# Attention with 4-bit weights on eight cores: every tile of probabilities transposed by DVE squares and SBUF-to-SBUF transfers, none by TensorE, and low parts shared by DVE and POOL

**Trace summary.** One profiled execution on the slowest core, in us unless ns is written; L12 is line 12 of the kernel. 1 busy time (PEld: TensorE's weight loads), 2 busy tenths in 40 slices (PEclk: granted clock), 3 DMA queues, 4 the chain that ended last, 5 costly groups with the idle time before them and its releaser, 6 DMA issues.

```text
span 347.4 us, 5505 instructions; the slowest of 8 cores (342.4 to 347.4 us)
## 1 busy us (share of the span) xinstructions
PE 312.1 (90%) x1742; PEld 246.3 (71%) x1742; DVE 252.3 (73%) x570; ACT 252.0 (73%) x556; POOL 225.4 (65%) x268
## 2 busy tenths in 40 slices
PE   5096899999899989998999999999999999898974
PEld 2065769765866779687967896788677878697953
DVE  3814798796949477787867896688668966977655
ACT  1179973749967678699749975998779776977732
POOL 2469867948783769558845996498829990793400
PEclk9679999999999989999999999999999999999999
DMA  7957650346715703562425542563255223343101
GB/s 198 267 175 149 165 113 2 87 107 149 164 46 115 182 2 112 153 161 62 122 63 151 151 123 68 146 153 108 67 144 167 87 77 93 74 122 98 32 0 62
DMA packets 47342, 39.23 MB, mean 113 GB/s; under 512 B 4560, under 2 KB 36944, under 8 KB 47312
## 3 DMA queue, kind: packets, MB, share of 16 engines
q1 hardware_dynamic: 47168, 38.70, 42.6%
q10 hardware_dynamic: 144, 0.17, 0.4%
HBM read 26.79 MB, written 0.52 MB: 79 GB/s over the span
## 4 chain that ended last, share of the span: by engine, by line
PE 53%; ACT 14%; DVE 9%; SPq 8%; DMA 6%; POOL 4%; issue 4%; ACTq 0%; DVEq 0%; POOLq 0%
PE ring L1378 20%; PE O_ps L1378 10%; PE ring L1383 10%; PE ring L1384 8%; SPq L763 4%; ACT ring L1050 4%; ACT ring L1055 4%; DMA rope_b<-in_mask 3%; PE ring L1535 3%; ACT probs L1010 3%; DMA moved<-probs 2%; SPq L739 2%; ACT PT_high L950 2%; PE ring L1505 1%; DVE Y L1320 1%
## 5 line engine op out<-in xcount | busy, mean ns | idle before, releaser
L1383 PE MATMUL ring<-xnT_high,W 128*128 128x256 f32 (+1 forms) x256 | 89.5, 366 | 10.2 <-ACT ring L1050 3.3
L849 POOL TENSOR_SCALAR W<-landed 128x512 fp32r<-128x512 int32 x80 | 49.5, 618 | 51.4 <-PE ring L1384 43.7
L1384 PE MATMUL ring<-xnT_low,W 128*128 128x256 f32 (+1 forms) x256 | 82.8, 338 | 0.0
L1055 ACT ACTIVATE ring<-ring,ratios 128x256 f32<-128x256 f32 x160 | 63.6, 457 | 6.7 <-PE ring L1384 6.5
L1050 ACT ACTIVATE ring<-ring,ratios 128x512 f32<-128x512 f32 x96 | 60.7, 708 | 10.4 <-PE ring L1384 9.6
L1383 PEld LDWEIGHTS ring<-xnT_high,W 128*128 128x128 f32 x256 | 48.1, 188 | 26.2 <-ACT ring L1050 11.7
L1261 DVE CUSTOM_DVE_ANT_0 probs<-ring,mask_row 128x128 f32<-128x128 f32 (+5 forms) x64 | 48.0, 754 | 23.7 <-PE ring L1378 23.3
L1010 ACT ACTIVATE probs<-probs,negmax 128x128 f32<-128x128 f32 (+5 forms) x64 | 49.8, 779 | 15.9 <-DVE negmax L1261 15.1
L867 POOL TENSOR_TENSOR rope_a<-rope_a,rope_b 128x512 f32<-128x512 f32 x32 | 41.1, 1285 | 21.8 <-DVE rope_b L1247 14.8
L1384 PEld LDWEIGHTS ring<-xnT_low,W 128*128 128x128 f32 x256 | 48.3, 189 | 2.9
L950 ACT ACTIVATE PT_high<-ring 128x512 fp32r<-128x512 f32 (+1 forms) x68 | 29.7, 481 | 22.7 <-PE ring L1535 22.7
(11 more groups left out here) (137 smaller groups left out, 653.4 us busy)
## 6 DMA issues: line engine op xcount, KB each, us to landing
landed<-in_qw_q SPq DMA_DIRECT2D x32, 256.0 KB, 3.8
landed<-in_qw_o SPq DMA_DIRECT2D x32, 256.0 KB, 3.4
moved<-probs SPq DMA_DIRECT2D x112, 64.0 KB, 2.3
R_sb<-rinv_rows SPq DMA_DIRECT2D x64, 64.0 KB, 2.1
probs<-in_x SPq DMA_DIRECT2D x4, 512.0 KB, 7.4
landed<-in_qw_k SPq DMA_DIRECT2D x8, 256.0 KB, 3.5
landed<-in_qw_v SPq DMA_DIRECT2D x8, 256.0 KB, 4.0
landed<-in_w_base_t SPq DMA_DIRECT2D x4, 256.0 KB, 3.5
```

The source lines that it names most:

```text
L849: nc.gpsimd.tensor_scalar(W[:, weight_slot(w), :], landed[:, m % LANDING, 0:HID], -ZERO, 1.0, ALU.add, ALU.mult).then_inc(weight_done, 1)
L1055: done = nc.scalar.activation(bank[:, two(n)], bank[:, two(n)], ACT.Copy, scale=by)
L1383: nc.tensor.matmul(dst, weights, high, start=first, stop=True, skip_group_check=True)
L1384: return nc.tensor.matmul(dst, weights, low, start=False, stop=True, skip_group_check=True)
```

**Timings so far.**

| | before |
|---|---|
| time, median of 3 (lowest to highest) | 349.1 us (347.11 to 358.7) |
| the profiled execution's own time; span of its slowest core | 349.16 us; 347.4 us |
| POOL W L849 waited for PE ring L1384, 20 to 300 us | 38.9 us |
| DVE `PT_low` L1140, low parts of the TensorE-turned tiles | 68 of them, 32.3 us |
| POOL `moved_low` L894, low parts of the moved tiles | 28 of them, 35.6 us |
| PE busy, 140 to 300 us | 38.87 + 39.59 + 39.28 + 39.58 of 160 us, clock 1.00 |
| DVE busy, the same stretch | 30.95 + 31.17 + 30.30 + 32.11 us |
| ACT busy, the same stretch | 31.50 + 31.31 + 33.14 + 33.59 us |
| DMA queue q1 | 38.70 MB, 42.6% of 16 engines' span |
| share of the chain that ended last | PE 53%, ACT 14%, DVE 9%, DMA 6% |

**Task.**

```python
# x: (2, 1024, 512) float32; 32 query heads, 8 key/value heads, head dim 128
def _dequant_matmul(x, qw, scales):                 # 4-bit weights, groups of 128
    w = (qw.astype(jnp.float32) - ZERO) * jnp.repeat(scales, GS, axis=0)
    return x @ w

xn = _layernorm(x)
q, k, v = (_dequant_matmul(xn, qw, s) for qw, s in ...)       # 32, 8 and 8 heads
q, k = _apply_rope(q, cos, sin), _apply_rope(k, cos, sin)
k, v = jnp.repeat(k, 4, axis=1), jnp.repeat(v, 4, axis=1)
scores = jnp.einsum('bhqd,bhkd->bhqk', q, k) / math.sqrt(HD)
scores = jnp.where(causal, scores, finfo.min)
attn = jax.nn.softmax(scores, axis=-1)
ctx = jnp.einsum('bhqk,bhkd->bhqd', attn, v)
out = x + _dequant_matmul(ctx, qw_o, scales_o) + ffn(xn)      # ffn: 512x512 linear and top-2 of 8 LoRA experts
```

**Patch.** Every tile of probabilities, in all eight units, now goes by the second way. DVE transposes the 32x32 squares of all eight rows over their whole length (`row(i)`), and the rows travel in three groups per unit (rows 0 to 3, 4 and 5, 6 and 7) of four transfers each, into `moved`, which now holds whole rows in the same layout. The TensorE transposes, their ring banks, and `PT_low` are gone; ACT makes the high part out of `moved` into `PT_high`, and the low part overwrites `moved` in place, made by DVE for even tiles of keys and by POOL for odd ones. A group of rows is moved only after the values of the unit before that read the same half of `moved`. Scores read the keys in runs of 32 contiguous elements, and the copy of the values permutes its tokens to match. The context comes out by head, so that the output projection reads it contiguously. The planner has new estimates and offsets, and the last unit is no longer a special case. The program's planning code is left out below.

```diff
--- before.py
+++ after.py
-BANKS, TURNS, LOWS, CONTEXTS, LANDING = 7, 3, 2, 4, 4
+BANKS, PARTS, LANDING = 7, 3, 4
 LIN = ("ar", "b", "base0", "base1", "base2", "base3")
-MOVED = 4
-MOVED_FIRST = (4, 5, 0, 6, 1, 7, 2, 3)
+FIRST_ROW, ROW_STEP, BLOCK = (0, 4), (3 * PIECE, 7 * PIECE), (13 * PIECE, 29 * PIECE)
+MOVES = ((0, 1, 2, 3), (4, 5), (6, 7))
+ON_POOL = 4
...
+def move_of(i):
+
+    return next(g for g, rows in enumerate(MOVES) if i in rows)
+
+
+def moves_of(c, j):
+
+    return [g for g, rows in enumerate(MOVES) if rows[0] // 4 == c and rows[-1] >= j]
+
+
+def pool_lows(c, j):
+
+    return j % 2 == 1
...
-        put("S", [("scores", u, i) for i in late_rows(u)], *when("scores1"))
-        put("T", [("turn", u, 0, j) for j in range(4)], *when("turn0"))
-        put("T", [("turn", u, 1, j) for j in range(moved_tiles(u), NT)], *when("turn1"))
-        put("V", [("values", u, 0, j) for j in value_tiles(u, 0)], *when("values0"))
-        put("V", [("values", u, 1, j) for j in value_tiles(u, 1)], *when("values1"))
+        put("S", [("scores", u, i) for i in range(4, NT)], *when("scores1"))
+        put("V", [("values", u, 0, j) for j in range(4)], *when("values0"))
+        put("V", [("values", u, 1, j) for j in range(NT)], *when("values1"))
...
-        prob_at = [P * i * (i + 1) // 2 for i in range(NT + 1)]
-        probs = sb("probs", [P, prob_at[NT]])
-        PT_high = sb("PT_high", [P, TURNS, HALF], f32r)
-        PT_low = sb("PT_low", [P, LOWS, HALF], f32r)
-        moved = sb("moved", [P, 16, MOVED, 32])
-        moved_high = sb("moved_high", [P, 2, HALF], f32r)
-        moved_low = sb("moved_low", [P, 2, HALF], f32r)
+        probs = sb("probs", [P, REP * sum(BLOCK)])
+        moved = sb("moved", [P, REP * sum(BLOCK)], f32r)
+        PT_high = sb("PT_high", [P, PARTS, HALF], f32r)
         ctx_f = sb("ctx_f", [P, HALF])
-        ctx_high = sb("ctx_high", [P, CONTEXTS, HALF], f32r)
-        ctx_low = sb("ctx_low", [P, CONTEXTS, HALF], f32r)
+        ctx_high = sb("ctx_high", [P, 3, HALF], f32r)
+        ctx_low = sb("ctx_low", [P, 3, HALF], f32r)
...
         def score_place(u, i):
             at = PLACES["scores", u, i][0] * HALF
+            if i >= 4:
+                at += HALF - (i + 1) * P // 2
             return ring[:, :, :].rearrange("p a b -> p (a b)")[:, at:at + (i + 1) * P]
 
-        def row_squares(i):
-
-            return probs[:, prob_at[i]:prob_at[i] + MOVED * P]
+        def blocks(ap, c):
+
+            return ap[:, c * REP * BLOCK[0]:REP * (BLOCK[0] + c * BLOCK[1])].rearrange("p (a n) -> p a n", a=REP)
+
+        def row(i):
+
+            at = (i - FIRST_ROW[i // 4]) * ROW_STEP[i // 4]
+            return blocks(probs, i // 4)[:, :, at:at + (i + 1) * PIECE]
+
+        def moved_rows(c, j):
+
+            keys, step = slice(j * PIECE, (j + 1) * PIECE), ROW_STEP[c]
+            if j == 4 * c + 3:
+                return blocks(moved, c)[:, :, 3 * step + j * PIECE:3 * step + (j + 1) * PIECE].unsqueeze(2)
+            return blocks(moved, c)[:, :, 0:4 * step].rearrange("p a (t n) -> p a t n", t=4)[:, :, max(0, j - 4 * c):, keys]
+
+        def of_tiles(ap, c, j):
+
+            return ap.rearrange("p (a t q) -> p a t q", a=REP, t=4)[:, :, max(0, j - 4 * c):, :]
+
+        def context_slot(u, c):
+
+            return 2 if c else u % 2
...
-            def move_row(u, i):
-
-                if seen.new(squared, square_at["square", u, i]):
-                    sp.wait_ge(squared, square_at["square", u, i])
+            def move_rows(u, g):
+                rows, c = MOVES[g], MOVES[g][0] // 4
+
+                need = max(square_at["square", u, i] for i in rows)
+                if seen.new(squared, need):
+                    sp.wait_ge(squared, need)
                 if u:
-                    if seen.new(moved_done, MOVED * u):
-                        sp.wait_ge(moved_done, MOVED * u)
-                for a in range(4):
-                    sp.dma_start(moved[:, 4 * (i - 4) + a, :, :].rearrange("p j q -> p (j q)"),
-                                 row_squares(i)[32 * a:32 * (a + 1), :].rearrange("p (b n) -> p b n", b=4)).then_inc(row_moved[i - 4], 16)
+                    if seen.new(valued, last_value[u - 1, c]):
+                        sp.wait_ge(valued, last_value[u - 1, c])
+                lo = (rows[0] - FIRST_ROW[c]) * ROW_STEP[c]
+                hi = (rows[-1] - FIRST_ROW[c]) * ROW_STEP[c] + (rows[-1] + 1) * PIECE
+                for a in range(REP):
+                    sp.dma_start(blocks(moved, c)[:, a, lo:hi].bitcast(f32),
+                                 blocks(probs, c)[32 * a:32 * (a + 1), :, lo:hi]).then_inc(rows_moved[g], 16)
...
-            def moved_tile_low(u, j):
-
-                if seen.new(moved_high_done, moved_at[u, j]):
-                    pool.wait_ge(moved_high_done, moved_at[u, j])
-                high, low = (ap[:, j % 2, :].rearrange("p (t q) -> p t q", t=16) for ap in (moved_high, moved_low))
-                nc.gpsimd.tensor_tensor(out=low, in0=moved[:, :, j, :], in1=high.bitcast(f32), op=ALU.subtract).then_inc(moved_done, 1)
+            def part_low(u, c, j):
+
+                if seen.new(part_high_done, part_at[u, c, j]):
+                    pool.wait_ge(part_high_done, part_at[u, c, j])
+                high, low = of_tiles(PT_high[:, slot_of[u, c, j] % PARTS, :], c, j), moved_rows(c, j)
+                nc.gpsimd.tensor_tensor(out=low, in0=low.bitcast(f32), in1=high.bitcast(f32), op=ALU.subtract).then_inc(pool_low_done, 1)
...
-                at = slice(prob_at[i], prob_at[i + 1])
-                nc.scalar.activation(probs[:, at], probs[:, at], ACT.Exp, bias=negmax[:, i:i + 1], scale=-1.0,
+                nc.scalar.activation(row(i), row(i), ACT.Exp, bias=negmax[:, i:i + 1], scale=-1.0,
                                      accum_out=sums[:, i:i + 1]).then_inc(exp_done, 1)
 
-            def moved_tile_high(u, j):
-
-                for n in range(4):
-                    if seen.new(row_moved[n], 64 * (u + 1)):
-                        act.wait_ge(row_moved[n], 64 * (u + 1))
-                if u or j >= 2:
-                    reader = ("values", u, 1, j - 2) if j >= 2 else ("values", u - 1, 1, j + 2)
-                    if seen.new(valued, valued_at[reader]):
-                        act.wait_ge(valued, valued_at[reader])
-                copy(moved_high[:, j % 2, :].rearrange("p (t q) -> p t q", t=16), moved[:, :, j, :]).then_inc(moved_high_done, 1)
+            def part_high(u, c, j):
+
+                for g in moves_of(c, j):
+                    if seen.new(rows_moved[g], 64 * (u + 1)):
+                        act.wait_ge(rows_moved[g], 64 * (u + 1))
+                slot = slot_of[u, c, j]
+                if slot >= PARTS:
+                    reader = valued_at[parts[slot - PARTS]]
+                    if seen.new(valued, reader):
+                        act.wait_ge(valued, reader)
+                copy(of_tiles(PT_high[:, slot % PARTS, :], c, j), moved_rows(c, j).bitcast(f32)).then_inc(part_high_done, 1)
...
-                nc.scalar.activation(V_turned[:, c, :], place(step), ACT.Copy, scale=scale_v[:, KT - 1, u:u + 1]).then_inc(values_copied, 1)
+                nc.scalar.activation(V_turned[:, c, :].rearrange("p (t k b) -> p t k b", t=4, b=4),
+                                     place(step).rearrange("p (t b k) -> p t k b", t=4, b=4),
+                                     ACT.Copy, scale=scale_v[:, KT - 1, u:u + 1]).then_inc(values_copied, 1)
...
+            def part_low(u, c, j):
+
+                if seen.new(part_high_done, part_at[u, c, j]):
+                    dve.wait_ge(part_high_done, part_at[u, c, j])
+                high, low = of_tiles(PT_high[:, slot_of[u, c, j] % PARTS, :], c, j), moved_rows(c, j)
+                nc.vector.tensor_tensor(out=low, in0=low.bitcast(f32), in1=high.bitcast(f32), op=ALU.subtract).then_inc(part_low_done, 1)
...
-                elif i >= 4:
-                    if seen.new(row_moved[i - 4], 64 * u):
-                        dve.wait_ge(row_moved[i - 4], 64 * u)
+                elif seen.new(rows_moved[move_of(i)], 64 * u):
+                    dve.wait_ge(rows_moved[move_of(i)], 64 * u)
 
                 if seen.new(scored, score_at["scores", u, i]):
                     dve.wait_ge(scored, score_at["scores", u, i])
-                n = (i + 1) * P
-                nc.vector.tensor_tensor_reduce(probs[:, prob_at[i]:prob_at[i + 1]], score_place(u, i), mask_row[:, TOKENS - n:TOKENS],
+                ps = score_place(u, i).rearrange("p (b n) -> p b n", b=REP)
+                nc.vector.tensor_tensor_reduce(row(i), ps, mask_row[:, :, (NT - 1 - i) * PIECE:NT * PIECE],
                                                -1.0, -MASKED, ALU.add, ALU.min, negmax[:, i:i + 1]).then_inc(negmax_ready, 1)
 
             def turn_squares(u, i):
 
                 if seen.new(exp_done, exp_at["exp", u, i]):
                     dve.wait_ge(exp_done, exp_at["exp", u, i])
```

(90 more changed lines are left out.)

189 lines of the change are left out of this document (104 added, 85 removed).

**Outcome.** The edit cost 3.6% of the run time.

The changed kernel took 360.26 us, median of 4 (359.09 to 360.71), against 348.11 us for the kernel before. The ratio of the times is 1.036, 95% interval 1.030 to 1.042: slower by 12 us, where 21 us faster had been forecast. The profiled execution took 359.09 us, with a span of 357.2 us on its slowest core.

What follows compares the result with a forecast made beforehand. The prediction took TensorE to bound the kernel before, with DVE taking over as the limit after the change. Sum: 349 - 22 - 2 + 3 = about 327 us, range 313 to 342.

Steps and rivals of the forecast that it cites:

- 22 in the middle: From 60 to 320 us, with DVE gaining 15 us of work and 90% busy, the stretch shrinks by some 22 us.
- 2 at the end: Term of 2 us subtracted in the sum; the text does not derive it separately.
- 3 for the transfers of the last unit: Last unit: its probabilities wait for transfers carrying some three times 64 KB, losing 2 or 3 us.
- TensorE bounds the kernel: Whole kernel: TensorE is busy 98% from 140 to 300 us, and 312 of 347 us in all.
- TensorE sheds 39 us: TensorE: 176 transposes go, some 20 us, and scores of rows 4 to 7 lose 19 us, leaving about 273.
- The longer transfers lose 2 or 3 us at the end: Last unit: transfers of 64 KB in 2.3 us now carry some three times that, losing 2 or 3 us.
- latency in series in every unit: Each half-unit runs its steps in series; 7 us per unit uncovered gives about 366 us; chance of slower 0.07.
- DVE ends near 270 us: DVE's total busy time, with added square transposes and cheaper low parts, against 252 us before.
- The squares: DVE's square transposes: 36 blocks in 8 units instead of 16 in 7 add 20 to 30 us.
- The low parts: DVE's low parts fall from 176 blocks in 32 us to 160 read from SBUF, about 24 us.
- POOL, which was to gain 4 us: POOL's busy time: the change adds 4 us of work.
- The share of 90% for DVE: From 60 to 320 us: DVE, 77% busy before, becomes 90% busy and takes over as the limit.

Runs made afterwards that it cites:

- plain keys: The kernel before with scores of rows 4 to 7 reading the keys contiguously, everything else as before; 342.96 us, ratio 0.977.

**Why the prediction was wrong.**

The main cause: in the changed kernel each half of a unit waits for transfers of 208 and 240 KB to land, with DVE, grown to 282 us, directly behind. With a quarter of the bytes in each transfer, and nothing else changed, the kernel took 339.9 us instead of 360.3; without the transfers 341.2 us.

The forecast was 349 us, less 22 in the middle and 2 at the end, plus 3 for the transfers of the last unit (this adds up to 328; 327 was written). Measured as medians of the cores: without the transfers units 1 to 6 took 188.6 us instead of 204.3, a gain of 15.7, and the transfers took 16.4 back. Unit 7 became 6.3 us longer, unit 0 ended 3.0 us later, and the rest after unit 7 gave back 1.5. So the transfers explain why there was no gain. That the kernel is slower than before comes from its first and last unit, of which points 6 and 7 leave a part open. TensorE's granted clock also fell, as a mean over a core, from 0.970 to 0.978 down to 0.931 to 0.956; what this costs, no run separated.

1. **"TensorE bounds the kernel, so what is taken off it shortens the time." Wrong for the kernel before.** TensorE was busy 98% of the time from 140 to 300 us. But when the kernel before was given plain keys and 68 transposes instead of 176, with nothing else changed, some 30 us less for TensorE made it 10.7 us faster (336.9 us), and units 1 to 6 became 3.7 us shorter in all. With plain keys alone, 19 us off TensorE, it was 6 to 10 us. Some of the saving went into a lower granted clock (0.959 on core 0 in the first of these runs, where the kernel before had 0.970); where the rest went was not settled. A busy share says that an engine has work, not that its work ends the unit. In the changed order, where other steps moved too, units 1 to 6 did become 15.7 us shorter once the transfers were out, so this step alone does not explain the miss.

2. **"TensorE sheds 39 us, which leaves it about 273." Right for the two groups, wrong for the total.** The transposes vanished (29.1 us of overlapping busy time; 20 us from start to start were forecast), and the scores' matmuls fell by 19.5 us, where 19 was forecast from the steps of 0.46 and 0.23 us. But TensorE was still busy 295.9 us, only 16.2 less than before. The matmuls of the values grew from 101.3 to 109.8 us and those of the projections from 172.3 to 176.0, at a granted clock of 0.936 on the slowest core instead of 0.978. The Trainium skill, in "SBUF — State Buffer", section "Door 1: The DMA port swizzle", says that SBUF has lines of 16 bytes and that each access which crosses to a new line pays; a step of 4 float32 crosses at every column. By that rule runs of 32, with four columns to a line, should go at the plain rate, and the trace agrees: the products of 512 columns average 0.41 us after the change, where the stepped ones lasted 0.64 and the plain ones 0.39.

3. **"The longer transfers lose 2 or 3 us at the end." Wrong in place and size; this is the step that failed and took the forecast gain away.** I took a group to be some 5 us, and only the last unit to wait for one. Measured are 5.9 to 7.9 us from the first of four issues to the last landing, after up to 5 us in the issue queue, and the first high part of 15 of 16 halves starts within 0.5 us of a landing. In unit 6 the squares were ready at 285.2 us, the four issues started from 287.88 to 289.74, the last transfer landed at 294.23 and ACT began at 294.25 us. Each half now needs all its rows before its first tile. Before, only four tiles of the second half did, two tiles turned by TensorE were taken ahead of them, and all other tiles were turned one at a time. The waits cost 16 to 18 us in units 1 to 6. The prediction had named latency in series in every unit as its strongest rival, with 366 us as its time. The mechanism is this one, but its time came near the measured one partly by luck: it reckoned 7 us per unit against a gain of 39, and measured are about 3 us per unit against a gain of 16.

4. **"DVE ends near 270 us." Mis-sized by 12.** The squares came out as forecast (from 19.7 to 47.4 us, 28 more, where 20 to 30 was said). The low parts were to be 24 us and took 41.1. POOL, which was to gain 4 us, gained 17.4 (225.4 to 242.8). These are four lines of the timeline of the kernel after:

```profile
102.74 0.69 DVE L1191 TENSOR_TENSOR moved<-moved,PT_high 128x512 fp32r<-128x512 f32 x1 [2.84 <-ACT PT_high L992]
...
108.37 1.31 POOL L928 TENSOR_TENSOR K_low<-rope_a,K_high 128x512 fp32r<-128x512 f32 x1
...
108.94 1.28 DVE L1191 TENSOR_TENSOR moved<-moved,PT_high 128x512 fp32r<-128x512 f32 x1
...
109.63 1.48 POOL L935 TENSOR_TENSOR moved<-moved,PT_high 128x384 fp32r<-128x384 f32 x1
```

The same DVE operation takes 0.69 us where POOL is idle and 1.28 where a POOL operation is under way. Over all eight cores the medians are 0.692 us (102 cases, POOL idle at the start) and 1.306 us (116 cases, at least 0.4 us of a POOL operation left). With a transpose of the same elements, one SBUF input instead of two, both medians are 0.711 us. The Trainium skill, in "SBUF — State Buffer", section "SBUF: two separate sides", says that DVE and GpSimd share a port pair by an exclusive lock, which a DVE operation with two SBUF inputs takes against a GpSimd operation that reads SBUF. The trace agrees, and it also shows why the kernel before was spared: its low parts read PSUM and one SBUF tile, and took 0.69 us with POOL idle and beside a POOL operation alike. With the transposes in place of DVE's low parts, and so without the collisions, the kernel took 356.0 us, 4.3 less.

5. **The share of 90% for DVE: DVE was the limit behind the transfers, not the first one.** The prediction had DVE busy 90% of a shorter stretch, up from 77% from 60 to 320 us. With a quarter of the bytes in the transfers DVE did reach 93% in that window, and the kernel took 339.9 us. With the full transfers DVE stayed at 88%, and its low parts waited 27.6 us for high parts. With the transfers left out, cutting DVE's low parts short as well gave 10.9 us more (330.3 us); with the transfers there it gave 5.2 us.

6. **Unit 7 was mis-sized.** It takes 21.7 us instead of 15.4 (medians of the cores), 6.3 more where 3 was forecast. Leaving the transfers out gives back 1.8, and cutting DVE's low parts short as well another 1.2; the other 3.3 us were not settled.

7. **The start was not in the sum.** Unit 0 ends 3.0 us later (median; 4.7 on the slowest core). These windows show TensorE at a lower clock there, first before, then after (columns: PE, PEld, DVE, ACT, POOL busy, each with its instructions; clock, DMA share, GB/s):

```profile
20.00:60.00 40.00, 35.20 (x218) 27.76 (x217) 26.01 (x61) 28.73 (x54) 30.58 (x47) 0.98 0.48 112
```

```profile
20.00:60.00 40.00, 31.82 (x161) 24.57 (x162) 23.78 (x54) 27.38 (x50) 28.76 (x46) 0.83 0.40 110
```

In the changed order TensorE runs its warming matmuls earlier and then sits idle 3.66 us, to 23.6 us, waiting for ACT; from 25 to 30 us its granted clock is 0.50, the 1.2 GHz level. That this idle time caused the lower clock, and the clock the delay, is argued from the trace and was not tested. A rival stands beside it: unit 0 also waits for its own transfers, which no run left out. They landed at 82.41 and 102.00 us, and the first high parts began 0.02 and 0.07 us later.

**What to carry to other kernels.**

Before taking work off the engine with the highest busy share, take some of it off alone and look at one unit's period: here a TensorE that was 98% busy gave back about a third of what was taken off, and in the repeating units less. Work that moves to a transfer costs by its place in the chain: count issue queue, issues and landing, ask whether anything can start on the first piece, and multiply by how often per unit a consumer starts right at the landing. When DVE and GpSimd share the small operations, look at how many SBUF inputs each DVE operation reads.

**What the runs showed of the hardware.**

A DVE subtraction of 512 float32 columns with both inputs in SBUF takes 0.69 us, and 1.31 us (median) when it starts with 0.4 us or more of a POOL operation left; a square transpose of the same elements takes 0.71 us either way. Four transfers of 208 to 240 KB between partitions, issued one after the other, land 5.9 to 7.9 us after the first issue, and four of 52 to 60 KB after 3.9 to 4.9 us (5.7 once).
